# Graph attention block on one core: the normalised output of a graph goes through PSUM, behind the next graph's node values

## The diff under test

The unit activations of the output norm (`unit_out`) write to `fps`, seen as `z_ps`, in place of `agg`, once the next graph's node values have been read from it. Gamma, beta and the upper half of the ELU read and write there, and the exponential reads there. The steps move to later heads: `unit_out` from head 3 to 6, gamma and beta from 4 to 6, the upper ELU from 5 to 7, the lower from 6 to 7. The transposes of graph b+2 into `fps` wait for the upper ELU. Node values move from head 4 to head 5 on PE, the exponents on ScalarE from head 4 to 5, the input's unit activations from 6 to 5. The subtraction of 1 from beta moves from ahead of the loop to head 3 of the first graph. The last graph's own output still works in `agg`.

```diff
--- before.py
+++ after.py
@@ -165,6 +165,7 @@
         mask8 = [m[:, :, :].bitcast(FP8) for m in mask]
         xp16 = [q[:, :, :, :, :].bitcast(BF16).rearrange("p t h a (c w) -> p t h a c w", w=2)[:, :, :, :, :, 1]
                 for q in xp]
+        z_ps = fps[:, :].rearrange("p (t f) -> p t f", t=T)
         factor = [q[:, :, :, 0, :].rearrange("p t h (c w) -> p c t h w", w=V)[:, :, :, :, DH] for q in xp]
         adj_j = adj8[:, :, :].rearrange("p t (k q r) -> p t k q r", k=K, r=R)
 
@@ -442,6 +443,9 @@
                 pe.wait_ge(ln_done, n + 1)
                 if not is_zero(n):
                     pe.wait_ge(values_done, n * 2)
+                if not (isinstance(n, int) and n < 3):
+                    pe.wait_ge(p_y, n - 2)
+                    settle(pe)
                 for t in range(T):
                     last = nc.tensor.transpose(fps[:, t * P:(t + 1) * P], xn[:, t, :], ident[:, :])
                 last.then_inc(hT_ps, 1)
@@ -556,6 +560,9 @@
                         mask_transpose(b + 1, mask_heads(b).index(h))
                     if front and h == 1:
                         scores(b + 1)
+                    if front and h == 5:
+                        pe.wait_ge(m_done, b + 2)
+                        node_values(b + 1, 0, T)
                     if h in mterm_heads(b):
                         mterm(b, p, mterm_heads(b).index(h))
                     if front:
@@ -563,9 +570,6 @@
                             maxima_by_row(b + 1, fps)
                         elif h == 3:
                             largest(b + 1, fps)
-                        elif h == 4:
-                            pe.wait_ge(m_done, b + 2)
-                            node_values(b + 1, 0, T)
                     if ahead and h == H - 1:
                         h_transpose(b + 2)
 
@@ -638,16 +642,18 @@
                                                 scale=rs[:, half, t:t + 1])
                 last.then_inc(ln_done, 1)
 
-            def unit_out(n, t0=0, t1=T):
+            def unit_out(n, dst, t0=0, t1=T, front=False):
                 act.wait_ge(p_shift, n + 1)
                 settle(act)
+                act.wait_ge(values_done, (n + 3) * 2 if front else Bn * 2)
+                settle(act)
                 for t in range(t0, t1):
-                    nc.scalar.activation(agg[:, t, :], agg[:, t, :], ACT.Identity, bias=shift[:, 1, t:t + 1],
+                    nc.scalar.activation(dst[:, t, :], agg[:, t, :], ACT.Identity, bias=shift[:, 1, t:t + 1],
                                          scale=rs[:, 1, t:t + 1]).then_inc(p_unit, 1)
 
             def out_exp(n):
                 act.wait_ge(p_z, n + 1)
-                nc.scalar.activation(e_out[:, :, :], agg[:, :, :], ACT.Exp, bias=1.0).then_inc(p_exp, 1)
+                nc.scalar.activation(e_out[:, :, :], z_ps, ACT.Exp, bias=1.0).then_inc(p_exp, 1)
 
             act.wait_ge(ws_done, 1)
             for h in range(2):
@@ -671,27 +677,28 @@
                         step = lambda: (rows_out(b + 1, fps), mask_out(b + 1, 1 - p, 0) if post else None)
                     if front and post and h == 2:
                         step = lambda: mask_out(b + 1, 1 - p, 1)
-                    if post and h == 3:
-                        step = lambda: unit_out(b - 1)
-                        at = 4
-                    if front and post and h == 4:
-                        step = lambda: exps(b + 1, 1 - p)
-                        at = 4
+                    if post and h == (6 if front else 4):
+                        step = lambda: unit_out(b - 1, z_ps, front=front)
+                        at = 2
                     if front and not post and h == 6:
                         step = lambda: unit_in(b + 2)
-                    if post and h == 5:
+                    if front and post and h == 5:
+                        step = lambda: (exps(b + 1, 1 - p), unit_in(b + 2) if ahead else None)
+                        at = 2
+                    if post and h == (7 if front else 6):
                         step = lambda: out_exp(b - 1)
-                    if ahead and post and h == 6:
-                        step = lambda: unit_in(b + 2)
+                        at = 0
                     if front and not post and h in (4, 5):
                         step = lambda: (exps(b + 1, 1 - p) if h == 5 else None, mask_out(b + 1, 1 - p, h - 4))
                     if h < H - 2:
                         gen(b, p, h + 2, step, at)
                     elif front:
-                        gen(b + 1, 1 - p, h + 2 - H, step)
+                        gen(b + 1, 1 - p, h + 2 - H, step, at)
+                    elif step:
+                        step()
 
             each_batch(act, batch)
-            unit_out(Bn - 1, 0, R)
+            unit_out(Bn - 1, agg, 0, R)
             for i, k in enumerate(LAST_ORDER):
                 act.wait_ge(p_z, Bn + i)
                 nc.scalar.activation(e_out[:, k * R:(k + 1) * R, :], agg[:, k * R:(k + 1) * R, :], ACT.Exp,
@@ -887,7 +894,7 @@
                 dve.wait_ge(p_mv, (n + 1) * T)
                 v.tensor_scalar(var[:, 1, :], mv[:, 1, :, 1], EPS, None, ALU.add).then_inc(p_var, 1)
 
-            def affine(n, t=slice(0, T), k=0):
+            def affine(n, z, t=slice(0, T), k=0):
                 if isinstance(n, int) and n == Bn - 1 and t.start:
                     dve.wait_ge(p_unit_dve, t.stop - t.start)
                 else:
@@ -895,14 +902,14 @@
                 dve.wait_ge(bet_done, 1)
                 w = t.stop - t.start
                 g_, b_ = (a[:, :].rearrange("p (a f) -> p a f", a=1).broadcast_to([P, w, F]) for a in (gam, bet))
-                v.tensor_tensor(agg[:, t, :], agg[:, t, :], g_, ALU.mult).then_inc(p_gam, 1)
+                v.tensor_tensor(z[:, t, :], z[:, t, :], g_, ALU.mult).then_inc(p_gam, 1)
                 dve.wait_ge(p_gam, n + 1 + k)
-                v.tensor_tensor(agg[:, t, :], agg[:, t, :], b_, ALU.add).then_inc(p_z, 1)
+                v.tensor_tensor(z[:, t, :], z[:, t, :], b_, ALU.add).then_inc(p_z, 1)
 
             def elu_upper(n):
-                dve.wait_ge(p_z, n + 1)
+                dve.wait_ge(p_exp, n + 1)
                 dve.wait_ge(x_res_ld, (n + 1) * 16)
-                v.scalar_tensor_tensor(x_res[:, :, :], agg[:, :, :], -1.0, x_res[:, :, :], ALU.max, ALU.add).then_inc(p_y, 1)
+                v.scalar_tensor_tensor(x_res[:, :, :], z_ps, -1.0, x_res[:, :, :], ALU.max, ALU.add).then_inc(p_y, 1)
 
             def elu_lower(n):
                 dve.wait_ge(p_y, n + 1)
@@ -941,8 +948,9 @@
             values(0, 0)
             split(0, 0, 0)
             split(0, 0, 1)
-            dve.wait_ge(affine_ld, 2 * 16)
-            v.tensor_scalar(bet[:, :], bet[:, :], -1.0, None, ALU.add).then_inc(bet_done, 1)
+            def lower_beta():
+                dve.wait_ge(affine_ld, 2 * 16)
+                v.tensor_scalar(bet[:, :], bet[:, :], -1.0, None, ALU.add).then_inc(bet_done, 1)
 
             def pieces(h1):
 
@@ -965,7 +973,11 @@
                         mask_g(b, p, h + 1)
                     elif front:
                         split(b + 1, 1 - p, 1)
+                        if post:
+                            elu_upper(b - 1)
                         mask_g(b + 1, 1 - p, 0)
+                    if h == 3 and not front:
+                        shifts(b - 1, 1, p_roots, p_shift)
                     if h - 1 in mterm_heads(b):
                         q = mterm_heads(b).index(h - 1)
                         find_lone(b, q)
@@ -985,7 +997,9 @@
                             keep_scores(b + 1, 1 - p)
                         if ahead:
                             ln_in(b + 2)
-                    if h == 3 and post:
+                    if h == 3 and not post:
+                        lower_beta()
+                    if h == 3 and post and front:
                         shifts(b - 1, 1, p_roots, p_shift)
                     if h == 4 and ahead:
                         shifts(b + 2, 0, ln_roots, ln_shift)
@@ -998,14 +1012,13 @@
                     if h == 3 and front:
                         row_max(b + 1)
                         max_diagonal(b + 1)
-                    if h == 4 and post:
-                        affine(b - 1)
-                    if h == 5:
-                        if post:
-                            elu_upper(b - 1)
-                        if front:
-                            values(b + 1, 1 - p)
-                    if h == 6 and post:
+                    if h == 5 and front:
+                        values(b + 1, 1 - p)
+                    if h == (6 if front else 5) and post:
+                        affine(b - 1, z_ps)
+                    if h == 6 and post and not front:
+                        elu_upper(b - 1)
+                    if h == (7 if front else 6) and post:
                         elu_lower(b - 1)
                     if not front:
                         pieces(h)
@@ -1017,7 +1030,7 @@
```

(2 more changed lines are left out.)

## What the kernel has to compute

```python
h = jnp.maximum(_layernorm(x, axis=-1), 0.0)
Wh = (h @ W).reshape(Bx, Nx, H, HEAD_DIM)
s1 = jnp.einsum('bnhd,d->bnh', Wh, a1)
s2 = jnp.einsum('bnhd,d->bnh', Wh, a2)
e = s1[:, :, None, :] + s2[:, None, :, :] + edge_emb[edge_types]
e = jnp.where(e > 0, e, 0.2 * e)
e = jnp.where((adj == 0)[..., None], jnp.float32(-1000000000.0), e)
alpha = jax.nn.softmax(e, axis=2)
o = jnp.einsum('bijh,bjhd->bihd', alpha, Wh).reshape(Bx, Nx, OUT_F)
mu = jnp.mean(o, axis=-1, keepdims=True)
var = jnp.mean(jnp.square(o - mu), axis=-1, keepdims=True)
hn = (o - mu) * jax.lax.rsqrt(var + LN_EPS) * ln_gamma + ln_beta
x = x + jax.nn.elu(hn)
```

## The kernel as it stood

| | before |
|---|---|
| time, median of 3 runs | 545.88 us (545.32 to 546.0) |
| profiled execution: time, span | 544.54 us, 542.7 us |
| PE busy | 424.3 us, 78% |
| VectorE (DVE) busy | 463.9 us, 85% |
| ScalarE (ACT) busy | 455.9 us, 84% |
| GpSimd (POOL) busy | 362.2 us, 67% |
| chain that ended last | DVE 30%, ACT 25%, issue 25%, PE 14%, POOL 5% |

### One profiled run, no edit

The page is one execution under the profiler, slowest core; times in us unless marked ns, Lnnn a source line. Parts: engine busy times, 40 slices in busy tenths (PEclk is TensorE's granted clock), DMA queues, the critical chain, the costliest instruction groups (busy, mean ns, idle before and its releaser), DMA issues.

```text
span 542.7 us, 15615 instructions
## 1 busy us (share of the span) xinstructions
PE 424.3 (78%) x6544; PEld 400.6 (74%) x6544; DVE 463.9 (85%) x736; ACT 455.9 (84%) x548; POOL 362.2 (67%) x200
## 2 busy tenths in 40 slices
PE   0946999796969869699778969698696989697950
PEld 0635999696868869588777968688695978697940
DVE  4158799996999879996999969998899969996896
ACT  3597989997999789998899879997899989991902
POOL 3048599999375864988478783769568783868401
PEclk9976999889888979799798899999798899897985
DMA  6577419285232922356141941338221421200021
GB/s 115 85 309 87 164 80 156 81 200 114 79 119 77 162 79 80 120 159 99 59 156 43 206 107 79 119 91 148 79 98 59 161 80 79 79 2 1 2 79 39
DMA packets 14387, 56.00 MB, mean 103 GB/s; under 512 B 1584, under 2 KB 1968, under 8 KB 10224
## 3 DMA queue, kind: packets, MB, share of 16 engines
q1 hardware_dynamic: 12144, 46.62, 23.4%
q0 software_dynamic: 2176, 8.39, 15.6%
HBM read 75.71 MB, written 4.46 MB: 148 GB/s over the span
## 4 chain that ended last, share of the span: by engine, by line
DVE 30%; ACT 25%; issue 25%; PE 14%; POOL 5%; DVEq 1%; POOLq 0%; ACTq 0%
ACT g L601 17%; DVE g L727 8%; PE acc L503 7%; DVE sumg L731 5%; POOL g L384 4%; ACT agg L645 3%; ACT xn L637 3%; DVE xp L839 2%; PE mps L524 2%; DVE xp L836 1%; DVE summ L746 1%; DVE agg L873 1%; PE fps L471 1%; DVE stats L880 1%; DVE stats L756 1%
## 5 line engine op out<-in xcount | busy, mean ns | idle before, releaser
L384 POOL TENSOR_SCALAR g<-s1bc,bigs 128x1024 uint8<-128x1024 f32 x161 | 300.7, 1867 | 113.2 <-PE acc L503 81.0
L601 ACT ACTIVATE g<-s1bc,bigs 128x1024 fp8e4<-128x1024 f32 x335 | 352.9, 1134 | 0.0
L503 PE MATMUL acc<-xp,g 128*128 128x102 bf16 x4096 | 224.7, 219 | 43.3 <-DVE sumg L731 33.2
L503 PEld LDWEIGHTS acc<-xp,g 128*128 128x128 fp8e4 x4096 | 218.6, 103 | 47.0 <-issue 46.4
L727 DVE TENSOR_TENSOR g<-g,mask 128x2048 uint32<-128x2048 uint32 x64 | 152.1, 2377 | 34.5 <-ACT g L601 33.7
L524 PE MATMUL mps<-xp,mask 128*128 128x136 bf16 x1536 | 120.5, 239 | 14.9 <-DVE summ L746 13.9
L524 PEld LDWEIGHTS mps<-xp,mask 128*128 128x128 fp8e4 x1536 | 115.0, 100 | 16.4 <-issue 16.4
L372 POOL TENSOR_TENSOR rs<-var,minus_half 128x8 f32<-128x8 f32 x16 | 53.4, 3338 | 52.0 <-DVE var L888 42.0
L731 DVE TENSOR_REDUCE sumg<-acc 128x272 f32<-128x816 f32 x64 | 63.9, 999 | 0.0
L645 ACT ACTIVATE agg<-agg,shift,rs 128x128 f32<-128x128 f32 x60 | 24.0, 480 | 45.2 <-DVE shift L766 45.2
L490 PE MATMUL fps<-w_sb,hT 128*128 128x128 f32 x128 | 25.4, 379 | 23.3 <-DVE m_bc L802 23.3
(11 more groups left out here) (77 smaller groups left out, 320.2 us busy)
## 6 DMA issues: line engine op xcount, KB each, us to landing
s1bc<-s_rows SPq DMA_DIRECT2D x32, 1024.0 KB, 5.3
adj<-in_adj_dram POOLq DMA_DIRECT2D x8, 1024.0 KB, 16.7
x_res<-in_x_dram SPq DMA_DIRECT2D x9, 512.0 KB, 3.7
x_ln<-in_x_dram SPq DMA_DIRECT2D x7, 512.0 KB, 4.5
out_dram<-x_res SPq DMA_DIRECT2D x7, 512.0 KB, 4.3
out_dram<-x_res SPq DMA_DIRECT2D x2, 256.0 KB, 2.0
s_rows<-sT SPq DMA_DIRECT2D x8, 32.0 KB
w_sb<-in_L_gnn_W_dram SPq DMA_DIRECT2D x1, 64.0 KB, 3.6
```

The lines of the kernel that those rows point to most:

```text
L384: pool.tensor_scalar(gu8[:, h % NG, j, :], s1bc[:, h, :], BIG, bigs2[p][:, j, h:h + 1], ALU.mult, ALU.add).then_inc(gen_pool, 1)
L503: last = nc.tensor.matmul(acc[h % 2][:, t, 0:CP].rearrange("p (a c) -> p a c", a=PARTS), g8[:, h % NG, j, t * P:(t + 1) * P], xp16[p][:, j ...
L601: nc.scalar.activation(g8[:, h % NG, j, :], s1, ACT.Relu, bias=bigs2[p][:, j, h:h + 1], scale=BIG, saturate=False).then_inc(gen_act, 1)
```

## Measured

Faster: a run takes 4.2% less time than it did.

The changed kernel takes 522.89 us (median of 4 runs, 521.3 to 523.06) against 545.8 us for the kernel before beside it: ratio 0.9575, 95% interval 0.9555 to 0.9595. The profiled execution's span is 521.0 us against 542.7 us. The granted clock hardly differs (mean 0.903 after, 0.893 before), so the difference is looked for in waits.

The account below looks back on a forecast made before the run. ScalarE and VectorE together were taken to set the pace. Gains of 12 to 21 us in six middle graphs, some 3 us in the last and 3 to 5 us at the start made about 22 us: 524 us, range 512 to 536 us.

Parts of the forecast that it names:

- both engines set the pace: Middle graphs: ScalarE and VectorE set the pace together; of 4.9 us ScalarE waits a graph, 2 to 3.5 us come back.
- the exponents as a small second item: ScalarE, middle graphs: putting the exponents behind two more tiles covers their wait of 2.3 us a graph.
- PSUM as a mere place: VectorE, middle graphs: gamma, beta and ELU in PSUM should take the same 1.2 us each.
- the start: Ahead of the first mask: VectorE waits 7.5 us for beta's load; with that moved, 3 to 5 us come back.
- 3 us in the last graph: Last graph: some 3 us gained, because the same wait stands there as in the middle graphs.
- the length of a graph: Middle graphs: one takes 60.2 us before the change, and the loop then closes in 57 to 58 us.
- The slower case: Turn of the graph: exponential and upper ELU lie open by 4 us, PE restarts late, 549 us; chance of slower 0.06.
- PE's node values: PE, middle graphs: once moved, the node values no longer hold up head 5; no separate size given.

## Looking back

### Why the prediction was right, and where its steps were not

**The main cause.** In a middle graph ScalarE is either at work or waits for VectorE: of 375.45 us for six graphs before the change it worked 345.65 and waited 29.6, of 358.50 us after it worked 341.32 and waited 17.0. Before, it waited 2.6 us a graph for the shift of the output norm (the bias of its unit activations, which VectorE computes) and 2.3 us for the exponents' input. The change puts tile work into both gaps: the unit activations come two to three heads later, and the exponents two tiles later. Runs divide the 16.95 us that the middle graphs gained: the whole new order with the output kept in SBUF took 9.8 us off them, and putting the output in PSUM another 7.1 us. The order pays only with the exponents' later place: with that alone put back, the changed kernel's middle graphs took 374.16 us, 1.3 us less than before the change. The start gave 5.4 us more, from moving the subtraction of 1 from beta, and the last graph took 0.7 us back: together the 21.7 us by which the span fell. How much of the order's 9.8 us each single step brings was not measured.

**Right: both engines set the pace, and ScalarE's waits are the gain to be had.** The prediction named 4.9 us of ScalarE waits a graph and said that 2 to 3.5 us would come back. 2.8 us did, but in part by luck: the prediction expected it all from the order, which alone gave 1.6 us a graph, and the rest came from PSUM. It also named what would be left: a VectorE wait for head 7's tiles of 1.5 to 2 us (11.2 us in five graphs, 2.2 us each), one of ScalarE before the exponential of about 1 us (7.9 us in six graphs, 1.3 us each), and a VectorE wait of about 1 us for node values (0.5 us in the first five graphs together, 2.3 us in the sixth).

**Failed: the exponents as a small second item.** The prediction said that two more tiles ahead of the exponents cover their wait of 2.3 us, and laid the weight on the unit activations. The cover is partial (8.2 us are left in six graphs, of 14.0), and the exponents carry at least as much of the weight. With the exponents alone put back, the changed kernel took 540.6 us: ScalarE arrived early and waited 26.6 us for their input instead of 8.2 us. With the unit activations moved one head later in the kernel before, behind the exponents, and gamma, beta and the ELU after them, the time rose from 545.6 to 553.4 us: the wait for the shift vanished and 36.3 us of waiting for the exponents' input took the place of 29.6 us. So moving the unit activations does not pay without the exponents; the eight activations had stood ahead of the exponents and filled time before their input was ready. Whether the exponents alone, moved in the kernel before, would pay was not run.

**Failed: PSUM as a mere place.** The prediction took gamma, beta and the ELU at the same 1.2 us each and gave the place no share in the gain. In PSUM they take that (1.21 to 1.23 us). But with the whole new order and the output kept in SBUF, the kernel took 531.7 us, 8.8 us more than the change, of which 7.1 us lie in the middle graphs. Adding beta took 1.94 us there in every middle graph, the next graph's first mask 3.12 instead of 2.28 us, and GpSimd's tiles 324.8 us in all instead of 306.7 us; gamma and the upper ELU kept their 1.21 us in the median. The sizes are measured; that the two engines hold each other up is read from these durations and was not isolated. The Trainium skill, page "SBUF — State Buffer", section "Who interferes with whom", says that a VectorE instruction with two SBUF inputs contends with a GpSimd instruction that reads SBUF. The trace agrees as far as it goes: gamma and beta have one SBUF input fewer with the output in PSUM, and never took over 1.24 us there. In SBUF it was beta's addition and not gamma's that grew, while the three of GpSimd's tiles beside these two instructions took 6.98 us in one graph instead of 5.91 us.

**Mis-sized: the start.** 3 to 5 us were expected from moving the subtraction of 1 from beta off the path to the first mask. The first mask began 6.6 us earlier (36.87 instead of 43.42 us), and 5.4 us were left at graph 1. With this move alone in the kernel before, the time was 540.75 us against 545.5 us, and its middle graphs were as long as ever (375.60 against 375.45 us).

**Failed: 3 us in the last graph.** VectorE's wait of 4.4 us for ScalarE's tiles is gone there, but its waits for PE's mask products rose from 2.7 to 6.9 us, and the stretch went from 69.59 to 70.28 us. The expected gain turned into a wait for PE.

**Mis-sized: the length of a graph.** The prediction took 60.2 us, which is the shortest interval between middle graphs in the trace (60.2 to 64.3 us); the mean of six is 62.6 us. It forecast 57 to 58 us after, and 59.8 us came. The two errors cancel in the difference, as do the start (too small) and the last graph (too large). The middles of its terms (16.5, 3 and 4 us) add up to 23.5 us, and it wrote about 22. That 524 us lies only 1.1 us from the measured 522.9 us is therefore luck in good part.

**The slower case did not come.** It was that the exponential and the upper ELU hold up the next graph, with PE's transposes behind them, by 4 us a graph. PE does wait there, 15.0 us in five graphs, 3.0 us each. No cost of it shows: with the output in SBUF and no such wait, PE waited 7.4 us a graph for the sums instead of 3.0 for the ELU and 1.8 to 3.4 for the sums. But that kernel was slower for other reasons too, so what the wait costs by itself was not isolated.

**No gain: PE's node values.** The prediction counted it as help that they no longer hold up head 5. With them put back ahead of head 5, the changed kernel took 521.7 us, as fast as with them moved.

### What to carry to other kernels

When an engine with a fixed order is busy or waiting all the time, sum its waits over a stretch that is cut at the same event in both traces: as long as its work stays the same, that sum, not one wait alone, bounds what a new order can win. Compare its count of instructions in both cuts too, since work can slip past the last one. A step moved away from before a wait takes its cover away (36.3 us of waiting instead of 29.6 us), so before moving it look at what will then stand ahead of the next wait. Run the new order with the old buffer as well, or a gain of the place is taken for one of the order (7.1 of 16.95 us here). A period is taken as a mean over all rounds, and a wait that vanishes on one engine counts only when no other is ready to take its place, as in the last graph here.

### What the runs showed of the hardware

The same VectorE instruction, adding beta to 128 x 1,024 floats, took 1.23 us in PSUM in every graph. In SBUF it took 1.22 us in the kernel before, where GpSimd stood idle beside it in all six middle graphs, and 1.94 us in every middle graph of the new order, two heads later, where GpSimd was at its tiles. A graph of each, before first:

```profile
263.47 1.22 DVE L900 TENSOR_TENSOR agg<-agg,bet 128x1024 f32<-128x1024 f32 x1
...
268.21 2.93 POOL L384 TENSOR_SCALAR g<-s1bc,bigs 128x1024 uint8<-128x1024 f32 x2 [6.45 <-PE acc L503]
```

```profile
263.37 6.98 POOL L385 TENSOR_SCALAR g<-s1bc,bigs 128x1024 uint8<-128x1024 f32 x3 [1.67 <-PE acc L504]
...
268.23 1.21 DVE L900 TENSOR_TENSOR agg<-agg,gam 128x1024 f32<-128x1024 f32 x1
...
269.48 1.94 DVE L902 TENSOR_TENSOR agg<-agg,bet 128x1024 f32<-128x1024 f32 x1
```

Gamma's multiplication, of the same shape and also beside GpSimd's tiles, kept its 1.21 us; but the tile of GpSimd that overlaps it and the split ahead of it took 4.22 us in all six middle graphs, and 3.14 to 3.16 us with gamma working in PSUM. GpSimd's own tiles of one shape went from 1.11 to 5.28 us in the changed kernel, with a median of 1.12 us. So 1.22 us for beta, read where GpSimd stood idle, did not hold at the new place in SBUF.
